# Two 16-head attentions: the order of steps written out as a plan, and the PSUM banks split 3 and 4

### What does this kernel compute?

```python
# attention 0: causal, head size 8
scores = einsum('bhqd,bhkd->bhqk', q, k)
attn = softmax(where(causal, scores, -inf) / sqrt(8), axis=-1)
x = layernorm(x + einsum('bhqk,bhkd->bhqd', attn, v) @ Wo + bo)
# attention 1 (first part of layer 0's feed-forward): not causal, head size 4
scores = einsum('bhsk,bhtk->bhst', Q[..., :4], K) / sqrt(4)
ao = einsum('bhst,bhtv->bhsv', softmax(scores, axis=-1), V)
# then 8 experts; layer 1: attention of another kind, 14 experts (not touched)
```

### What was edited?

The sorted list is replaced by a string for each attention: a letter takes the next step of its kind. K, Q, M, T, S, W, O are keys, queries, max, top, score, weigh and out, and U, P, C, R, I are sums, spread, pack, reciprocal and inverse. The banks become three for maxima and small pieces and four for scores. In attention 0 two jobs instead of three are `late`. The semaphore of the spread denominators becomes two. In attention 1, every maximum tile of the first job but the first gets one matmul without use (512 columns, into bank 7) before it.

```diff
-def attention_steps(jobs, late):
...
+def attention_steps(jobs, late, plan):
+    last, made = len(jobs) - 1, []
...
+    early, delayed = range(last - late + 1), range(last - late + 1, last + 1)
+    streams = {
+        "K": made,
...
+        "M": [("max", n, i) for n, job in enumerate(jobs) for i in range(len(job.maxima))],
+        "T": [("top", n, 0) for n in range(last + 1)],
+        "S": [("score", n, i) for n, job in enumerate(jobs) for i in range(len(job.tiles))],
+        "W": [("weigh", n, c) for n, job in enumerate(jobs) for c in job.chunks],
...
+    steps = [streams[letter].pop(0) for letter in plan.replace(" ", "")]
...
-WORK, TILES = 4, 3
+WORK, TILES = 3, 4
...
-    s_dn, s_rd, s_rr, s_ct = (ph.sem(x) for x in (
-        "denominators_spread", "reciprocals", "reciprocals_back", "context"))
+    s_dn = [ph.sem(f"denominators_spread{i}") for i in range(2)]
+    s_rd, s_rr, s_ct = (ph.sem(x) for x in ("reciprocals", "reciprocals_back", "context"))
...
                     if n + i == 0:
                         K.keep_warm(pe, 14 if first else 5)
+                    elif n == 0 and not first:
+                        K.keep_warm(pe, 1)
...
-        attention_phase(nc, K, hb, "attn0", [...], HD ** -0.5, 3, small,
+        attention_phase(nc, K, hb, "attn0", [...], HD ** -0.5, 2, CAUSAL_PLAN, small,
...
+CAUSAL_PLAN = (
+    "KQKQMMMMKMMMKMMMMMMMT "
+    "MKMSMMSMSMMMKSMMSMSSSMMMMSWMMSMWMMMSMMMWMWMT "
+    "OMMSMSSMSMKSSMMSMWMSMSMSMSSMSSMMSSMWMMSMWMSMSMSSSMSMMSWWWT "
+    "MSMKSSMSMSSMSMMWWMMOSMSSMSSMSSMMSWMSSMMSSMMWWMSMSSMSMMSSMSMWMSSRMMWWT "
+    "SMSMMSSMSMSWWSMMSSSOMSMMSSSMMWSMSMSMMSMWWMIMSSMMSSSMMSSMSMWRWWT "
+    "SMSSMSMSSSWWMSMSMOSSISMSMWWSSSMSMSMSSMRMSSMSWWSMMSSSSMT "
+    "MWWSMSSSIMSMWWSMOMSSRSMST "
+    "SSMWWSMSMMSSMSIWWSRSMOSSSMSMMWST "
+    "IWRWWSOSSSUSSSSPWSSSIWCWWOUPC")
+OWN_PLAN = (
+    "KKQKMMMMMMMKMMMMMMMMMMMT "
+    "MSSMSMSKMSMSMWWMSMSMSMWMSMSMSKMWWWMT "
+    "SMSSSMMMSSWWMOSKMSMSSMMWWWMSSMSKMSSMSMMWWWMST "
+    "SSMSMMSSWWMOSMSSMSMWWWSRMMSSSSMMSMWWSMSMSSMIWWRWOT "
+    "USSSPSSSWWSSSISWWSSSWSSSCWWWOUPC")
```

More of the change, by code:

```diff
@@ L408 @@
-MAX_FROM, MAX_TO, TOP_AT, KEYS_AT, RECIPROCAL_AT, INVERSE_AT = -0.3, 0.7, 0.8, 0.0, 0.1, 2.6
-LAG = 2
+def attention_steps(jobs, late, plan):
+    last, made = len(jobs) - 1, []
+    for job in jobs:
+        made += [("keys", job.g, x) for x in job.halves if ("keys", job.g, x) not in made]
+    early, delayed = range(last - late + 1), range(last - late + 1, last + 1)
+    streams = {
+        "K": made,
+        "Q": [("queries", 0, x) for x in sorted({job.q0 // BANK for job in jobs if not job.g})],
+        "M": [("max", n, i) for n, job in enumerate(jobs) for i in range(len(job.maxima))],
+        "T": [("top", n, 0) for n in range(last + 1)],
+        "S": [("score", n, i) for n, job in enumerate(jobs) for i in range(len(job.tiles))],
+        "W": [("weigh", n, c) for n, job in enumerate(jobs) for c in job.chunks],
+        "O": [("out", n, 0) for n in range(last + 1)],
+        "R": [("reciprocal", n, 0) for n in early],
+        "I": [("inverse", n, 0) for n in early],
+        "U": [("sums", n, 0) for n in delayed],
+        "P": [("spread", n, 0) for n in delayed],
+        "C": [("pack", n, 0) for n in delayed],
+    }
+    steps = [streams[letter].pop(0) for letter in plan.replace(" ", "")]
+    assert not any(streams.values())
+    return steps
@@ L410, with attention_phase @@
 WORK_STEPS = ("max", "top", "inverse", "sums", "spread", "pack")
-WORK, TILES = 4, 3
+WORK, TILES = 3, 4
 RING, OUTPUTS = 3, 4
-def attention_phase(nc, K, hb, tag, jobs, scale, late, ahead=(), first=False):
+def attention_phase(nc, K, hb, tag, jobs, scale, late, plan, ahead=(), first=False):
     ph = Phase(nc, tag)
@@ L436, in attention_phase @@
     s_st, s_p, s_pv, s_oe = (ph.sem(x) for x in ("scores", "exp_done", "weighed", "outputs_read"))
-    s_dn, s_rd, s_rr, s_ct = (ph.sem(x) for x in (
-        "denominators_spread", "reciprocals", "reciprocals_back", "context"))
+    s_dn = [ph.sem(f"denominators_spread{i}") for i in range(2)]
+    s_rd, s_rr, s_ct = (ph.sem(x) for x in ("reciprocals", "reciprocals_back", "context"))
     s_ctc = [ph.sem(f"context_packed{i}") for i in range(2)]
     s_ahead = ph.sem("ahead")
-    steps, last = attention_steps(jobs, late), len(jobs) - 1
+    steps, last = attention_steps(jobs, late, plan), len(jobs) - 1
     nq = max(job.q0 + job.qw for job in jobs)
@@ L480, in _ @@
                     sp.dma_start(dn[:, n % 2, 0:qw // 32],
-                                 oe[n % OUTPUTS][ONE::32, 0:qw].rearrange("j (a f) -> j a f", a=32)).then_inc(s_dn, 16)
+                                 oe[n % OUTPUTS][ONE::32, 0:qw].rearrange("j (a f) -> j a f", a=32)).then_inc(s_dn[n % 2], 16)
                 if kind == "reciprocal":
@@ L627, in _ @@
                     f = jobs[n].qw // 32
-                    dve.wait_ge(s_dn, 16 * (n + 1))
+                    dve.wait_ge(s_dn[n % 2], 16 * (n // 2 + 1))
                     dve.reciprocal(rd[:, 0:f], dn[:, n % 2, 0:f]).then_inc(s_step, 1)
@@ L1465, in build @@
             small += [(w[:], t[f"rw{i}"]), (b[:], t[f"rb{i}"].partition_broadcast(P)), (rank[:], t[f"rank{i}"])]
-        attention_phase(nc, K, hb, "attn0", [Job(g, q0, qw, True) for q0, qw, g in CAUSAL_ORDER], HD ** -0.5, 3, small,
+        attention_phase(nc, K, hb, "attn0", [Job(g, q0, qw, True) for q0, qw, g in CAUSAL_ORDER], HD ** -0.5, 2, CAUSAL_PLAN, small,
                         first=True)
@@ L1469, in build @@
         project_phase(nc, K, hb, "project1", 1, K.xto[:])
-        attention_phase(nc, K, hb, "attn1", [Job(g, 0, OWN, False) for g in range(G)], (HD // 2) ** -0.5, 2,
+        attention_phase(nc, K, hb, "attn1", [Job(g, 0, OWN, False) for g in range(G)], (HD // 2) ** -0.5, 2, OWN_PLAN,
                         ex0.loads(t, 0))
```

### Where does the old version spend its time?

How to read it: one execution, slowest core, us unless ns; L and a number is a source line. 1 busy time by engine, 2 the same in 40 slices (tenths; PEclk the granted TensorE clock), 3 DMA queues, 4 the chain that set the end, 5 groups by cost and what they waited for, 6 DMA issues and landing times. The chain is left out here.

```text
span 471.5 us, 7382 instructions; the slowest of 8 cores (465.5 to 471.5 us)
## 1 busy us (share of the span) xinstructions
PE 410.0 (87%) x2489; PEld 250.5 (53%) x2489; DVE 296.7 (63%) x743; ACT 233.8 (50%) x451; POOL 117.3 (25%) x178
## 2 busy tenths in 40 slices
PE   5879899999999997778499997788899898997992
PEld 2436555455446544443465563776474454544892
DVE  7389997979447600548888700445859869574533
ACT  1504276767876563440267772447375333322653
POOL 5041504321124222009500000504001365510000
PEclk9877899999999998786599997698979999999898
DMA  5260010000000000013005100790614100000000
GB/s 119 52 148 1 1 36 9 3 6 6 6 8 6 11 2 1 0 37 90 0 1 159 29 6 1 215 284 13 161 28 120 40 0 1 0 1 1 2 1 11
DMA packets 24953, 19.09 MB, mean 40 GB/s; under 512 B 11124, under 2 KB 22484, under 8 KB 24660
## 3 DMA queue, kind: packets, MB, share of 16 engines
q1 hardware_dynamic: 24484, 18.23, 15.5%
q0 software_dynamic: 432, 0.39, 0.3%
HBM read 10.96 MB, written 1.18 MB: 26 GB/s over the span
## 5 line engine op out<-in xcount | busy, mean ns | idle before, releaser
L559 ACT ACTIVATE attn_pr<-psum 128x512 f32<-128x512 f32 (+1 forms) x216 | 112.6, 585 | 55.0 <-PE psum L693 54.0
L681 PE MATMUL psum<-kpad,qp 128*128 128x512 f32 (+3 forms) x256 | 94.4, 436 | 6.5 <-ACT qp L545 2.2
L618 DVE TENSOR_REDUCE attn_mx<-psum 128x1 f32<-128x512 f32 x128 | 82.1, 684 | 14.0 <-PE psum L681 13.6
L693 PE MATMUL psum<-qp,kpad 128*128 128x256 f32 (+3 forms) x320 | 80.1, 341 | 1.4 <-ACT attn_pr L559 1.0
L614 DVE CUSTOM_DVE_ANT_0 psum<-psum,maskq_sb 128x128 f32<-128x128 f32 (+3 forms) x128 | 59.1, 521 | 25.1 <-PE psum L681 24.5
L681 PEld LDWEIGHTS psum<-kpad,qp 128*128 128x128 f32 x256 | 47.7, 206 | 50.4 <-issue 27.6
L693 PEld LDWEIGHTS psum<-qp,kpad 128*128 128x128 f32 x320 | 53.8, 196 | 22.5 <-ACT attn_pr L559 13.0
L706 PE MATMUL psum<-attn_pr,v 128*32 128x256 f32 (+3 forms) x640 | 61.3, 455 | 0.4 <-POOL attn_pr L522 0.2
L515 POOL TENSOR_SCALAR kpad<-kc,rows_sb,onerow_sb 128x512 fp32r<-128x512 f32 x48 | 36.2, 773 | 23.3 <-DMA kc<-khi 23.3
L522 POOL TENSOR_SCALAR_AFFINE_SELECT attn_pr<-attn_pr 128x512 f32<-128x512 f32 x32 | 20.4, 637 | 79.0 <-ACT attn_pr L559 79.0
L130 PE MATMUL psum<-maskq_sb 128*128 128x512 bf16 (+1 forms) x124 | 33.8, 427 | 4.3 <-PEq L67 3.1
(11 more groups left out here) (189 smaller groups left out, 619.2 us busy)
## 6 DMA issues: line engine op xcount, KB each, us to landing
ex_w<-in_w SPq DMA_DIRECT2D x44, 128.0 KB, 3.6
kc<-khi SPq DMA_DIRECT2D x12, 128.0 KB, 2.3
attn_qa<-attn_qa SPq DMA_DIRECT2D x2, 512.0 KB, 4.1
attn_kb<-attn_ka SPq DMA_DIRECT2D x2, 512.0 KB, 4.6
attn_values<-attn_vs SPq DMA_DIRECT2D x2, 512.0 KB, 3.8
ex_w<-attn_values SPq DMA_DIRECT2D x2, 512.0 KB
kc<-klo SPq DMA_DIRECT2D x6, 128.0 KB, 2.3
qp<-qhi SPq DMA_DIRECT2D x6, 128.0 KB, 2.4
```

Of the source, the lines that this page charges most:

```text
L559: act.activation(pr[chunk_no[n, c] % RING][:, j:j + heads, a:a + w], tiles[at % TILES][:, 0:heads * w].rearrange("p (j q) -> p j q", q=w), ...
L618: last_read = dve.reduce_max(dst, w[:, 0:heads * keys].rearrange("p (j k) -> p j k", j=heads), AX.X, negate=True)
L681: last = pe.matmul(w[:, keys * h:keys * h + keys], qp[:, job.g, q:q + P], kpad[:, job.g, j + h, BANK * x:BANK * x + keys], start=True, sto ...
L693: last = pe.matmul(tiles[at % TILES][:, job.at(c, h)], kpad[:, job.g, j + h, P * c:P * c + P], qp[:, job.g, job.q0 + a:job.q0 + job.qw], s ...
```

### How long did it take before?

| what | value |
|---|---|
| time of the kernel, 3 runs | median 474.29 us (473.22 to 481.76) |
| profiled execution | 473.25 us, slowest core's span 471.5 us |
| attention 0 in the span | maxima begin at 24.9 us, last pack matmuls end at 185.2 us |
| attention 1 in the span | maxima begin at 213.2 us, last read of its sums at 288 us |
| busy, whole span | PE 87%, PEld 53%, DVE 63%, ACT 50%, POOL 25% |
| slice 96 to 108 us | PE 12.00 of 12, DVE 8.91, ACT 8.54; granted clock 1.00 |
| slice 216 to 228 us | PE 7.06 of 12, DVE 11.86, POOL 12.00; granted clock 0.50 |

### What happened to the run time?

The kernel now needs 4.1% less time.

The changed kernel takes 456.79 us (median of four runs, 453.63 to 462.12) against 476.21 us for the kernel before in the same comparison: ratio 0.959, with an interval of 0.9459 to 0.9721. The profiled execution took 453.63 us, its slowest core 451.9 us against 471.5.

The account below looks back on a forecast made before the run. The prediction took TensorE to set the pace in the middle of both attentions. Its terms, about 5.4 + 3 + 2 + 1.5 = 12 us, took 474 to 462 us, with 454 to 471 in 8 cases of 10.

Parts of the forecast that it names:

- TensorE sets the pace: In the middle of both attentions TensorE issues without a gap while VectorE and ScalarE keep a quarter of their time free.
- Fewer changes to 32-column weights: At both attentions' weigh steps: thirty runs fewer at 0.18 us each save 5.4 us, up to 10 with the part inside.
- strongest way to a slower kernel: Grouped weigh steps stall scores, three banks hold up maxima: 21 us back, 483 us; slower by over 2%: 0.06.
- A fourth score bank: In the stretches that wait on ScalarE, it lets TensorE run ahead: 1 to 2 us.
- The keys ahead of the maxima: At attention 0's head, padded keys move into VectorE's idle time before its first maximum: 2 to 3 us less.
- One late job fewer: In attention 0, one job fewer divided by matmuls saves 1 us of fills, and its products; 2 us in the sum.
- The matmuls without use: In attention 1's opening, where VectorE's reductions set the pace, they cost at most 1 us before the clock rises.

### Why was the prediction right, and where its sum was not?

The main cause of the 4.1% is the order of the steps that TensorE goes through, in two parts, of which the second paid only on top of the first, and a fourth score bank that this order can use. (Maximum steps fill banks that VectorE empties, score steps fill banks that ScalarE empties, and weigh steps multiply the exponentials with the values, in 32 columns of weights a head.) With the sorted order put back and the rest of the change kept, nothing of the gain was left (ratio 1.008 to the kernel before). From there the plan's places for all steps but the weigh steps brought the ratio to 0.9807, about 13 us, and weigh steps side by side brought it to 0.959, about 10 us more. The fourth score bank is worth 4.9 us with the plan (median core span 455.7 us with the old split, 450.9 with the new) and costs the sorted order about 2 us (ratios 1.0043 and 1.008, intervals that overlap).

- **TensorE sets the pace: right.** The forecast read it from gapless issue while VectorE and ScalarE had a quarter of their time free. Over 72 us in the middle of attention 0 PE was busy 70.82 us before and 72.00 after, and VectorE's busy time rose from 56.59 to 61.41.
- **Fewer changes to 32-column weights, 5.4 us and up to 10 with a part that couldn't be separated: right in kind, and the upper figure is the measured one.** With the plan's weigh steps pulled apart again, and nothing else moved, the time rose by 10 us for 32 more changes, 0.32 us each. The timeline shows as much: 0.20 around the step, where 0.18 was forecast, and 0.12 inside it (two steps of 512 columns side by side took 1.86 us from start to start, one alone 0.99).
- **That this saving could be counted run by run was the weak step.** Pairing the weigh steps in the sorted order removed 36 changes and shortened them by 3.1 and 1.5 us in the two attentions, yet the ratio to the kernel before went from 1.008 to 1.0146, about 3 us more: TensorE's idle time rose by 3 to 4 and by 2 to 3 us, as the maximum steps met at banks that VectorE had not read. The forecast had named this as its strongest way to a slower kernel (grouped weigh steps stall the scores, and three banks hold up the maxima); the part about the maxima does come true, only not in the plan.
- **What the sum left out: the places of the other steps, 13 us.** The forecast read the plan's strings for their weigh steps and the keys at the head only. That the mixing of maxima and scores matters is shown by the same plan with the two bunched, maxima first: the kernel took 492.67 us, 36 above the change, and the weight loads of maximum matmuls waited 14.9 us for VectorE in a window of 72 us, where they waited 3.9 in the plan. While VectorE reads a maximum bank, TensorE has a score bank to fill, and the other way round.
- **A fourth score bank, 1.5 us: too small.** Under the plan it is worth 4.9 us in all. Attention 0 alone, from its first top matmuls, gains 5.8 us (139.0 to 133.2) and attention 1 gains 2.8 (57.1 to 54.3), both on the slowest of the cores, less what the three other banks cost at the head.
- **The keys ahead of the maxima, 3 us saved: wrong.** The first top matmuls came 1.5 us later on the slowest core, 0.7 by the median of the cores. The padding moved as foreseen, but with three banks for small pieces the fourth of them waited 1.99 us for ScalarE, and the 14 warming matmuls began after it. With four banks and the same plan the first top matmuls came at 34.4 us (36.2 before; 1.6 us earlier by the medians): about half of the term is there with the old banks, and the new ones take it.
- **One late job fewer, that is, one job fewer divided by matmuls, about 2 us: nothing.** With the sorted order and the old banks, the rest of the change measured 1.0043 of the kernel before. The matmuls saved, 2.7 us, were replaced by one wait of 2.12 us for the reciprocals that the job now gets by a transfer.
- **The matmuls without use, at most 1 us: not seen.** In attention 1 the top step waits for a VectorE instruction that GpSimd seems to hold up, before and after, as told below; their price goes into that wait. They bring nothing either: with them, in the sorted order with the old banks, TensorE's granted clock from 216 to 222 us was 1.00 where it had been 0.50, yet the first top matmuls of attention 1 came at 229.46 us (229.89 before) and the stage took 59.7 us (59.3). They weren't taken out alone.

The terms of the forecast make 12 us and the ratio makes about 19.5 of 476.2. The forecast 462 us is 5 us above the measured 456.79. That it came so close is in part luck: the keys and the late job, 5 us of the sum, brought nothing, the weigh steps and the bank brought 10 and 5 us for 5.4 and 1.5, and the 13 us of the other places were not counted at all.

What stays open is how the 13 us divide between mixing and other differences of the plan. Counted in attention 0's strings, a maximum step stands next to a score step 154 times in the plan, 130 times in the sorted order and 35 times in the bunched plan. Bunching cost this attention 28 us for 119 such places, 0.24 us each; at that price the 24 between sorted order and plan make 6 us, an estimate, and less than the 10 us (151.2 to 141.4) that the places brought there. In attention 1 (54, 41 and 13 times) they brought nothing: 59.4 us sorted, 60.2 with the plan's weigh steps pulled apart, 54.3 with them together. In the last three jobs, which have half the work, the plan's top steps also come much closer: from the fifth to the eighth 35.0 us instead of 47.6, from the first to the fifth 76.9 instead of 81.7. No run took these apart.

### What carries over to other kernels?

An engine at 98% busy can still have a tenth to give: count what it does in a window, and measure from start to start. In a list that every engine follows, alternate the steps whose buffers are emptied by different engines, and put side by side those that need the other layout of weights; test the two together, as pairing the weigh steps alone lengthened the time here. How buffers are split belongs to the order: the same split cost about 2 us, hardly clear of the noise, under one and brought 5 under the other.

### What did the runs show of the hardware?

A VectorE instruction that takes 0.17 us elsewhere, with both inputs in SBUF and 8 columns, took 6.20 us before and 3.51 us after, at the end of attention 1's first maxima. These are lines from the timelines of all engines, first of the kernel before:

```profile
223.54 6.20 DVE L624 TENSOR_TENSOR mz<-attn_mx 128x8 fp32r<-128x8 f32 x1
```

and of the kernel after:

```profile
196.91 18.02 POOL L500 TENSOR_SCALAR kpad<-kc,rows_sb,onerow_sb 128x512 fp32r<-128x512 f32 x24 [8.71 <-DMA kc<-khi]
...
210.92 3.51 DVE L609 TENSOR_TENSOR mz<-attn_mx 128x8 fp32r<-128x8 f32 x1
...
214.58 0.66 PE L648 MATMUL psum<-identr,mz 128*128 128x128 f32 x2 [3.84 <-DVE mz L609]
...
226.88 0.17 DVE L609 TENSOR_TENSOR mz<-attn_mx 128x8 fp32r<-128x8 f32 x1
```

GpSimd runs 24 instructions without a pause, and VectorE's ends only 0.5 us before that chain does (214.43 and 214.93 us); before, they ended at 229.74 and 230.23, and the top matmuls began at 229.89. In the other traces VectorE's ends at most 1.3 us before the chain. VectorE's reductions from PSUM in the same time kept their 0.6 us. The Trainium skill's page SBUF — State Buffer, section SBUF: two separate sides, says that the two engines share a pair of ports under an exclusive lock for a whole instruction. The trace agrees with a lock, and shows more than one instruction's wait: 3.51 us is between four and five of GpSimd's 0.75 us (18.02 / 24). So the start of attention 1's scores seems to be set by GpSimd's padding of keys, whose 18 us the change left as they were; no run shortened it.
